# Block 1's queries, keys and scores moved into the first turn, and the second turn reordered, in an eight-block attention and expert kernel

### What is the reference?

```python
x = x + tanh(g_xattn[0]) * attention(layernorm(x), keys and values: ctx_2048 and the layer's own)   # wq, wk, wv, wo
x = x + tanh(g_ffn[0])   * ternary_ffn(layernorm(x))                # silu(x w1) * (x w3) @ w2, weights -1, 0, +1 times a scale
x = x + tanh(g_xattn[1]) * recurrence(k=layernorm(x), v=ctx_2048)   # decayed running sums along each sequence, a quotient
x = x + tanh(g_ffn[1])   * experts(layernorm(x))                    # 2 shared + 8 routed hidden chunks, top 2 of 8
```

### What does the change do?

Block 1's rows are loaded ahead of the other weights, their statistics are taken after block 0's, and they are normalised to `x3` while block 0's queries are formed. Their transposes go through the two `sums` banks after block 0's scores, with high and low parts in `zm_h` and `zm_l`; block 1's queries and keys are formed after block 0's attention product, where 30 products of ones become 2 and another 10 become 6. Block 1's scores and softmax come at the first turn's end. The low parts of the gate weights move from the start of the second turn into the first turn's feed-forward, and three pieces of the up weights to the start of the second. In the second turn the order on every engine is new: the values come before the recurrence's keys, the recurrence's divisions between the feed-forward's chunks, and its output's transposes (`z3T`) behind the last chunk. The diff is cut: left out are the counting of semaphores (`shared`, `norm`), new semaphores, and the choice of the tile that block 1's products read.

```diff
 
-SECOND = [("A", "ctxT0"), ("A", "ctxT1"), ("A", "z0T0"), ("A", "z0T1"), ("A", "q0"), ("A", "q1"), ("A", "k0"), ("A", "k1"),
-          ("W", "z2T0"), ("W", "z2T1"), ("A", "u0"), ("A", "u1"), ("A", "v0"), ("A", "v1")] + TRANSIT[TRANSIT.index(("A", "scores")):]
-
-APART = [("A", "ctxT0"), ("A", "ctxT1")]
+APART = [("A", name) for name in ("ctxT0", "ctxT1", "z0T0", "z0T1", "k0", "k1")]
+
+
+def opening_uses():
+
+    def uses(turn, stage, *names):
+        return [(turn, (stage, name)) for name in names]
+    attention = ("z0T0", "z0T1", "q0", "q1", "k0", "k1", "u0", "u1", "v0", "v1", "scores", "pT", "wo0", "wo1")
+    return (uses(0, "A", *attention) + uses(1, "A", "q0", "q1") + uses(0, "A", "z1T0", "z1T1") + uses(1, "A", "ctxT0", "ctxT1", "scores")
+            + uses(1, "A", "u0", "u1", "v0", "v1") + uses(1, "W", "z2T0", "z2T1") + uses(1, "A", "pT", "wo0", "wo1", "z1T0", "z1T1")
+            + uses(1, "W", "yT0", "yT1", "z3T0", "z3T1", "route", "logits"))
+
+
+OPENING = opening_uses()
 
 CHUNKS = [("M", c) for c in range(10)] + [("A", c) for c in range(6)]
...
                 sp.dma_start(route_w[:, :, 0:E], router.rearrange("(k p) e -> p k e", p=P)).then_inc(route_in, 16)
-                sp.wait_ge(bn_done["A"], 1)
-                sp.dma_start(attention_rows(Turn(1, NB, True)), x_rows[1]).then_inc(x_in, 16)
...
                     if not first:
-                        sp.wait_ge(rstd_done["A"], t.count("A", 2, 0))
+                        sp.wait_ge(rstd_done["A"], t.count("A", 2, 1 if t.second else 0))
                     sp.dma_start(ctx_row, ctx_rows[t.i]).then_inc(ctx_row_in, 16)
                     if not first and not t.second:
                         sp.wait_ge(sums_free, t.before(SUMS))
                         sp.dma_start(xa[:], x_rows[t.i]).then_inc(x_in, 16)
                 if first:
+                    sp.dma_start(attention_rows(Turn(1, NB, True)), x_rows[1]).then_inc(next_x_in, 16)
                     other_weights()
                 if t.on["M"]:
...
+            def next_z_T(t):
+
+                pe.wait_ge(z_done["A"], t.norm("A", 1))
+                pe.wait_ge(first_ctx_free, KH)
+                for h in range(KH):
+                    for r in range(NT):
+                        last = nc.tensor.transpose(sums[h][:, r * P:(r + 1) * P], x3[:, r, h * P:(h + 1) * P], ident[:])
+                    last.then_inc(next_z_full, 1)
+
             def z_T(t, stage, which, source, n):
-                pe.wait_ge(z_done[stage], t.count(stage, 2, n))
+                pe.wait_ge(z_done[stage], t.norm(stage, n))
                 for h in range(KH):
                     turn_rows(t, stage, f"{which}{h}", source, h)
 
@@ -547,27 +576,32 @@
                                      start=False, stop=True, skip_group_check=True).then_inc(full, 1)
 
             def q_and_k(t):
-                wait_taken(pe, t, "A", "z0T0", "z0T1", claims=("A", "q0"))
+                if t.second:
+                    pe.wait_ge(next_z_free, KH)
+                else:
+                    wait_taken(pe, t, "A", "z0T0", "z0T1", claims=("A", "q0"))
+                z_h, z_l = own_parts(t)
                 for w, name in enumerate("qk"):
                     if t.fixed and t.i == 0:
                         weights_split(f"w{name}")
                     for m in range(KH):
-                        bank, full = claim(t, "A", f"{name}{m}")
+                        bank, full = (sums[m], next_k_full) if t.second and w else claim(t, "A", f"{name}{m}")
                         cols = slice(m * P, (m + 1) * P)
                         for k in range(KH):
                             last = split_product(bank[:], (qkv_h[:, w, k, cols], qkv_l[:, w, k, cols]),
-                                                 (za_h[:, k], za_l[:, k]), k == 0, k == KH - 1)
+                                                 (z_h[:, k], z_l[:, k]), k == 0, k == KH - 1)
                         last.then_inc(full, 1)
 
             def values(t):
                 if t.fixed and t.i == 0:
                     weights_split("wv")
+                z_h, z_l = own_parts(t)
                 for pair in range(2):
                     bank, full = claim(t, "A", f"v{pair}")
                     for r in range(2):
                         rows_ = slice((2 * pair + r) * P, (2 * pair + r + 1) * P)
                         for k in range(KH):
-                            last = split_product(bank[:, r * D:(r + 1) * D], (za_h[:, k, rows_], za_l[:, k, rows_]),
...
             def scores(t):
-                wait_taken(pe, t, "A", "k0", "k1", claims=("A", "scores"))
+                if t.second:
+                    pe.wait_ge(next_k_free, KH)
+                else:
+                    wait_taken(pe, t, "A", "k0", "k1", claims=("A", "scores"))
...
                 if first:
-                    keep_clock(10)
+                    next_z_T(t1)
+                    keep_clock(6)
                 probs_T(t)
                 m_down(4)
...
                 if first:
-                    keep_clock(30)
-                z_T(t, "A", "z1T", za_row, 2)
+                    keep_clock(2)
+                    q_and_k(t1)
+                z_T(t, "A", "z1T", x3 if first else za_row, 2)
                 m_up(9)
                 m_down(7)
...
                 if first:
-                    z_T(t1, "A", "z0T", za_row, 1)
+                    scores(t1)
                 if w:
                     route(t)
...
                         down(t, ("A", c - 2))
-                q_and_k(t)
-                keys_T(t)
                 context_out(t)
                 values(t)
-                scores(t)
-                keep_clock(10)
+                keys_T(t)
                 probs_T(t)
                 keep_clock(3)
                 attend(t)
                 keep_clock(30)
                 z_T(t, "A", "z1T", za_row, 2)
                 keep_clock(6)
-                f_up(0)
+                for c in range(4):
+                    f_up(c)
                 y_T(t)
-                f_up(1)
-                f_up(2)
-                f_up(3)
+                f_up(4)
+                f_up(HC - 1)
                 z_T(t, "W", "z3T", zw_row, 2)
-                f_up(4)
+                down(t, ("A", HC - 2))
                 route(t)
-                f_up(HC - 1)
+                down(t, ("A", HC - 1))
                 logits_T(t)
-                down(t, ("A", HC - 2))
-                down(t, ("A", HC - 1))
 
             def closing(t):
...
                                          sums[h][:].rearrange("p (t n) -> p t n", t=NT), ACT.Copy).then_inc(first_ctx_free, 1)
+
+            def next_z_high(t, h):
+                act.wait_ge(next_z_full, h + 1)
+                nc.scalar.activation(zm_h[:, h], sums[h][:], ACT.Copy).then_inc(za_h_set, 1)
+
+            def next_keys():
+                for m in range(KH):
+                    act.wait_ge(next_k_full, m + 1)
+                    nc.scalar.activation(keys[:, m, :, 0:4:3], sums[m][:].rearrange("p (t q s) -> p t q s", t=NT, q=2),
+                                         ACT.Copy).then_inc(next_k_free, 1)
 
             def context_high(t, *which):
...
                     first_context_T()
+                    normalise(t1, "A", 1, attention_rows(t1), x3, rstd_w, shift_w)
                     context_high(t, 0)
...
                 m_high(4)
+                if first:
+                    next_z_high(t1, 0)
                 softmax(t)
+                if first:
+                    next_z_high(t1, 1)
                 m_chunk(5, high=False)
                 probs_T(t)
                 if first:
                     keep_context(t)
                     high("down")
+                    high("gate")
+                    queries(t1)
                 m_chunk(6)
-                normalise(t, "A", 2, xa, za_row, rstd_a, shift_a)
+                normalise(t, "A", 2, xa, x3 if first else za_row, rstd_a, shift_a)
                 m_chunk(7)
                 m_chunk(8)
                 high_parts(t, "A", "z1T", za_h, za_h_set)
                 if first:
-                    high("gate")
+                    next_keys()
                 m_chunk(9)
                 if m:
...
                 if first:
-                    normalise(t1, "A", 1, attention_rows(t1), za_row, rstd_a, shift_a)
+                    context_high(t1)
                 if w:
                     high_parts(t, "W", "z3T", zm_h, zm_h_set)
...
                 if first:
-                    high_parts(t1, "A", "z0T", za_h, za_h_set)
-                    context_high(t1)
+                    softmax(t1)
                 if w:
                     route(t)
...
                 rows = attention_rows(t)
-                queries(t)
-                own_keys(t, 0)
+                context_out(t)
                 normalise(t, "W", 1, x2, zw_row, rstd_w, shift_w)
-                own_keys(t, 1)
+                values(t)
                 key_weights(t)
-                context_out(t)
```

(107 more changed lines are left out.)

### What does the profiler show before the change?

One profiled execution on the slowest core, in us unless ns is written; L12 is line 12 of the kernel. 1 busy time (PEld: TensorE's weight loads), 2 busy tenths in 40 slices (PEclk: granted clock), 3 DMA queues, 4 the chain that ended last, 5 costly groups with the idle time before them and its releaser, 6 DMA issues.

```text
span 721.4 us, 13038 instructions
## 1 busy us (share of the span) xinstructions
PE 694.7 (96%) x4540; PEld 593.5 (82%) x4540; DVE 527.4 (73%) x989; ACT 372.9 (52%) x712; POOL 357.1 (49%) x364
## 2 busy tenths in 40 slices
PE   8998898999999999999999999999999999999996
PEld 7787777888888887898878888888878888787885
DVE  4776988767878577776877678784877678798532
ACT  5765526754475446753376535754367534633231
POOL 2114313735538264554538265463637355396364
PEclk9999999999999999999999999999999999999999
DMA  8700000201111102210111011110113010011121
GB/s 289 195 30 1 1 30 1 90 15 44 59 36 61 25 30 60 74 29 29 49 53 59 15 44 58 59 44 15 29 58 88 15 44 29 16 59 45 60 68 49
DMA packets 31875, 37.04 MB, mean 51 GB/s; under 512 B 2958, under 2 KB 23140, under 8 KB 31844
## 3 DMA queue, kind: packets, MB, share of 16 engines
q1 hardware_dynamic: 31844, 36.63, 16.5%
HBM read 32.30 MB, written 4.33 MB: 51 GB/s over the span
## 4 chain that ended last, share of the span: by engine, by line
PE 79%; DVE 9%; POOL 5%; issue 3%; ACT 2%; DMA 1%; POOLq 0%; DVEq 0%; ACTq 0%
PE gate_ps L513 19%; PE sums L513 18%; PE up_ps L513 17%; PE transit L513 11%; PE transit L505 4%; PE up_ps L481 3%; PE transit L630 2%; POOL hid_l L1262 2%; POOL act_sb L1271 2%; PE transit L610 2%; DVE wk L1573 1%; PE transit L654 1%; DVE gate_l L1385 1%; ACT hid_h L1030 1%; DVE wk L1557 1%
## 5 line engine op out<-in xcount | busy, mean ns | idle before, releaser
L1262 POOL TENSOR_TENSOR hid_l<-act_sb,hid_h 128x512 fp32r<-128x512 f32 x120 | 162.7, 1356 | 180.4 <-ACT hid_h L1030 180.4
L1538 DVE SCALAR_TENSOR_TENSOR act_sb<-act_sb,gate_ps 128x512 f32<-128x512 f32 (+1 forms) x128 | 86.5, 676 | 108.4 <-ACT act_sb L1012 108.2
L1030 ACT ACTIVATE hid_h<-act_sb 128x512 fp32r<-128x512 f32 (+1 forms) x128 | 80.4, 628 | 96.6 <-POOL act_sb L1271 76.7
L1271 POOL TENSOR_TENSOR act_sb<-act_sb,late 128x512 f32<-128x512 f32 x64 | 94.3, 1473 | 53.6 <-DVE act_sb L1540 48.3
L513 PE MATMUL sums<-down_h,hid_h 128*128 128x256 f32 x320 | 91.4, 286 | 3.8 <-POOL hid_l L1262 3.8
L513 PE MATMUL sums<-down_l,hid_h 128*128 128x256 f32 x320 | 90.3, 282 | 0.0
L513 PE MATMUL sums<-down_h,hid_l 128*128 128x256 f32 x320 | 90.2, 282 | 0.0
L1540 DVE TENSOR_TENSOR act_sb<-act_sb,up_ps 128x512 f32<-128x512 f32 x120 | 82.4, 687 | 4.1
L1012 ACT ACTIVATE act_sb<-gate_ps 128x512 f32<-128x512 f32 x80 | 47.2, 590 | 70.7 <-PE up_ps L513 60.9
L513 PEld LDWEIGHTS sums<-down_h,hid_h 128*128 128x128 f32 x320 | 60.6, 189 | 8.2 <-issue 5.0
L513 PEld LDWEIGHTS sums<-down_l,hid_h 128*128 128x128 f32 x320 | 60.8, 190 | 2.0
(11 more groups left out here) (214 smaller groups left out, 1712.7 us busy)
## 6 DMA issues: line engine op xcount, KB each, us to landing
late<-combine_rows SPq DMA_DIRECT2D x64, 256.0 KB, 3.1
ctx_tok<-in_ctx SPq DMA_DIRECT2D x8, 512.0 KB, 4.0
xa<-in_x SPq DMA_DIRECT2D x7, 512.0 KB, 3.5
out_x<-late SPq DMA_DIRECT2D x7, 512.0 KB, 3.2
wk<-in_L_ffn_w SPq DMA_DIRECT2D x2, 682.0 KB, 7.6
down_raw<-in_L_ffn_w_down SPq DMA_DIRECT2D x1, 1024.0 KB, 8.4
gate_raw<-in_L_ffn_w_gate SPq DMA_DIRECT2D x2, 512.0 KB, 7.0
up_raw<-in_L_ffn_w_up SPq DMA_DIRECT2D x2, 512.0 KB, 5.9
```

The costliest lines, as they stand in the source:

```text
L1030: nc.scalar.activation(hid_h[0:n, pos], act_sb[0:n, pos], ACT.Copy).then_inc(hid_h_set, 1)
L1262: nc.gpsimd.tensor_tensor(hid_l[:, pos], act_sb[:, pos], hid_h[:, pos].bitcast(F32), ALU.subtract).then_inc(hid_l_set, 1)
L1271: nc.gpsimd.tensor_tensor(act_sb[:, pos], act_sb[:, pos], comb_sb[:, pos], ALU.mult).then_inc(weighted, 1)
L1538: nc.vector.scalar_tensor_tensor(mine, mine, 1.0, gate_ps[pos][0:hidden_rows(chunk)], ALU.add, ALU.mult).then_inc(gated_one, 1)
```

### What were the times without the change?

| what | value |
|---|---|
| time, median of 3 runs (us) | 723.83 (722.88 to 723.88) |
| profiled execution (us), its span | 723.37, 721.4 |
| PE busy, weight loads | 694.7 us (96%), 593.5 us |
| DVE busy | 527.4 us (73%) |
| ScalarE (ACT) busy | 372.9 us (52%) |
| GpSimd (POOL) busy | 357.1 us (49%) |
| granted PE clock | full in all 40 slices |
| chain of waits, share of the span | PE 79%, DVE 9%, POOL 5%, ACT 2% |

### Did it help?

The edit cost 1.4% of the run time.

| | before | changed |
|---|---|---|
| time, median (us) | 723.58 (722.88 to 723.88, 4 runs) | 733.25 (732.36 to 735.29, 4 runs) |
| ratio to before | | 1.0141, 95% interval 1.0122 to 1.016 |
| span of the profiled execution (us) | 721.4 | 730.4 |
| mean granted PE clock | 1.00 | 0.988 |

What follows compares the result with a forecast made beforehand. TensorE was taken to bound from the third turn on, so the gain is that turn's earlier first expert product. First turn +1, mid-turn -8, turn's end +5 gave -2 us: 721.8 us, range 717.5 to 725.5.

Steps and rivals of the forecast that it cites:

- what is given back at the turn's end: End of the second turn: most of the 8 us gained in mid-turn is lost again, +5 us in the sum.
- the attention product at 80.5 us: Second turn: block 1's attention product starts near 80.5 us, at 88.5 before; values still formed and copied first.
- the third turn 2 us earlier than before: Third turn's start: 2 us earlier than before, with the last chunk's down product near 120 us.
- the first turn's 1 us: First turn: ends about 1 us later, from ScalarE's added copies and VectorE's fuller feed-forward.
- the divisions between the gates: Second turn's end: the recurrence's four divisions and quotients between the gates make VectorE pace the chunks; no separate size.
- the serial tail: Behind the second turn's last chunk: output's transposes, norm, copy, low parts and routing product follow one another; no separate size.
- its strongest way to be wrong: TensorE waits in the tail and second turn's head, clock falls, third turn late: about 727 us; slower by over 0.2%, 0.22.
- VectorE and the serial path bound the second turn: Second turn: bound by VectorE, busy 47.5 of 53.9 us, and scores-to-feed-forward serial path, not TensorE.
- the queries and keys cost TensorE nearly nothing: First turn: block 1's queries and keys, 5.7 us, replace 60 products of ones filling 6.96 us, so nearly free.
- gained in mid-turn: Middle of the second turn: 8 us gained by the attention product's earlier start.

Runs made afterwards that it cites:

- the first fillers: Changed kernel with products of ones in TensorE's second-turn waits (20, 6, 24, 30, 10 and 8): 736.55 us, 1.0184 of before.

### Why was the prediction wrong?

A gain of 2 us was forecast, 721.8 us with a range to 725.5; the kernel took 733.25 us, 9.7 us more than before.

**The main cause** is the new order of the second turn, with the waits of TensorE that it opened and left unfilled, and not the work moved out of that turn. With the moved work in the first turn, the old order in the second and 34 more products of ones in it than the changed kernel has, the kernel took 723.16 us, the same as before within its uncertainty; the new order costs the 10.1 us between that and 733.25. Two kernels split this sum. With the new order and products of ones that just fill its waits, so that the granted clock stays at 1.00, it took 726.63 us: about 3.5 us are the order at full clock, and about 6.6 us come through the lost clock (4.9 of them can be followed in the start times of the second turn). With the changed head of the second turn and the old order of its second half (divisions ahead of the gates, the output's transposes ahead of the last chunks) it took 725.01 us, 8.2 us less. The two overlap, as 6.6 and 8.2 are together more than 10.1: the old second half lost clock too (0.57 in the mean from 100 to 108 us), and yet took 19.5 us from the quotient's transposes to the third turn, for 19.7 before at full clock. So there the loss seems to have cost little, as it fell where TensorE had other work and slack; that is read from the start times and was not tried by itself.

The mechanism: VectorE works almost without a gap from 95.75 to 116.6 us, and what it does first decides which chain is late. The change put three gates ahead of the recurrence's second quotient, so that quotient's transposes moved from 103.02 to 111.99 us, although block 1's feed-forward began 4.10 us earlier. Five chunks' products stood behind them on TensorE before, and the third turn started 19.7 us later; now only two did, and it still started 18.7 us later, because the recurrence's own path is serial: its addition, statistics, factors, norm, transposes, low parts and routing product follow one another, and little other work is left to fill them. That path is 15.7 us at full clock and was 14.8 us with the swap on GpSimd described below. The kernel with the old second half had 19.5 us there (103.98 to 123.48), with four chunks' products in it. So the 9 us by which the quotient came later reached the third turn almost whole (7.9 us).

**The step that failed** is the size of what is given back at the turn's end. The forecast had the attention product at 80.5 us and the third turn 2 us earlier than before, and gave back 5 us between them (6.0 by these two marks, since the 80.5 us already hold the first turn's 1 us, which the sum adds once more). Measured between the same two products it was 13.0 us (47.2 for 34.2): 1.0 up to the first feed-forward product and 12.0 behind it (34.7 for 22.7). The forecast named the divisions between the gates and the serial tail; it did not count what they cost. Three things were left out of its size, and they overlap:

- TensorE waited 3.76 us for the quotient and 3.27 us for the norm, and within about 1 us of its next product the granted clock stood at 0.50. The forecast had this only as its strongest way to be wrong, with about 727 us. With the waits filled and the clock at 1.00, 4.9 us came back by the start times: 1.9 us before the first feed-forward product and 3.0 us behind it. The lost clock is part of what the order costs: the clock was full in all 40 slices before, and the change both opened the waits and took out products of ones. By the page "TensorE: Matmul & The Clock Gate" of the Trainium skill, section "What's actually happening", the default state of the clock is throttled and activity releases it; the trace agrees, with 1.00 in every slice before, where products of ones filled the long waits, and 0.50 behind the two waits just named, which nothing filled.
- GpSimd makes the row factors of the recurrence's output behind the fourth chunk's low part. VectorE's statistics were complete at 116.6 us, the factors at 121.6. With the two swapped on GpSimd the kernel took 729.26 us, 4.0 us less. By the start times the output's transposes came 3.0 us sooner behind the quotient's, and the path behind them was 0.9 us shorter, where the clock now held at 1.00.
- VectorE's operations slow down beside GpSimd's. The second quotient took 1.78 us where the first took 0.69, and the addition at 101.75 us took 1.77 where its like at 93.31 took 0.72, each with a low part running on GpSimd. With the old second half, where no low part fell on them, the two took 0.69 and 0.74 us.

**What was right, and what was off by less.** That VectorE and the serial path bound the second turn, not TensorE, holds. That the queries and keys cost TensorE nearly nothing in the first turn holds too: from block 0's attention product to its first feed-forward product it took 11.52 us for 11.50. The products of ones that they replaced were 30 and not 60, as each leaves two records, but their 6.96 us were read rightly. The end of the first turn was forecast 1 us later and came 2.4 us later (the last down product at 68.55 for 66.11); 1.65 us of that were there at block 0's first feed-forward product, where ScalarE had normalised block 1 ahead of block 0's query copies and waited 2.35 us for its factors. The attention product was forecast near 80.5 us and started at 83.45; at full clock it started at 81.29. So 5.1 us were gained in mid-turn and not 8.

**Why the move alone brings nothing.** It takes 7.26 us of low parts from the head of VectorE's second turn, but VectorE can use only 1.95 of them: with the old order it idled 5.54 us until the recurrence's weights were there, and started its key scans at 77.50 us for 79.45. It lost these 1.95 us at once, as the scans took 4.31 us for 2.36: GpSimd weighed the recurrence's inputs beside them, which before it did beside the low parts. So the value scans started at 81.74 us, as before. The attention product came 0.5 us earlier than before (88.06 for 88.52), and from the first feed-forward product on the turn was as long as before to 0.01 us.

Not settled: how the 8.2 us of the second half split between the divisions' place and the place of the output's transposes, since only the two together and the GpSimd swap were tried; what products of ones in its waits would bring the kernel with the old second half; what the place of three pieces of the up weights at the turn's head is worth by itself; and the 1.1 us that the changed kernel lost behind the third turn's start (599.7 us to the end for 598.6).

### What carries over to other kernels?

Where one engine serves two chains, forecast for each chain when its last operation on that engine ends, and add what follows it serially; interleaving by turns delays the chain with the longer rest, here 15 to 20 us of rest behind the quotient. Work taken off a busy engine's head is worth only what the engine can start earlier: look at what its next operation waits for. Look also at what a neighbouring engine did beside the moved work: what follows now meets it instead (the key scans, 4.31 us for 2.36). Count every new wait of TensorE twice, once as a wait and once as products that may run at half clock behind it, and when filling such a wait count its length in the time of one filler, since a filler that is too long delays the chain itself (736.55 us for 726.63).

### What did the runs show of the hardware that was not expected?

A float32 product of 128x128 ones leaves two records in the trace and takes about 0.23 us (48 records in 5.63 us, 60 in 6.86 us), so "x60" stands for 30 products; taking it for 60 made the first fillers twice too long (736.55 us for 726.63).

In front of the recurrence's keys PE idled 2.25 us in three kernels with the same instructions up to there. In the changed kernel and in the one with the GpSimd swap the clock fell behind that wait, in the one with the old second half it stayed at 1.00; the attention product took 2.90, 3.31 and 1.95 us. The same wait may or may not cost the clock. Ten runs of the kernel with the old second half fit this: four with a mean clock of 0.995 took 723.18 to 724.15 us, six with 0.990 or 0.991 took 724.97 to 726.24.

The pair of key scans on VectorE took 4.33 us in the changed kernel, where GpSimd weighed the inputs for 2.8 us of it, and 2.36 us in the kernel before; one low part of the gate weights took 1.77 us beside GpSimd where three together had taken 1.89 us while GpSimd was mostly idle:

```profile
57.30 1.89 DVE L1430 TENSOR_TENSOR gate_l<-gate_raw,gate_h 128x512 fp32r<-128x512 f32 x3
...
63.51 1.77 DVE L1430 TENSOR_TENSOR gate_l<-gate_raw,gate_h 128x512 fp32r<-128x512 f32 x1
...
79.51 4.33 DVE L1603 TENSOR_TENSOR_SCAN wk<-fades,wk 128x520 f32<-128x520 f32 x2 [3.22 <-ACT wk L1033]
```

The 7.26 us that stood at the head of VectorE's second turn before the change are five such pieces; GpSimd worked beside them from 72.19 to 75.16 and from 76.11 to 78.98 us. At the rate of the three pieces five would take 3.2 us, an estimate, so more than half of their cost was their neighbour's. By the page "SBUF — State Buffer" of the Trainium skill, section "Who interferes with whom", a VectorE instruction with two SBUF inputs contends with a GpSimd instruction that reads SBUF, and one of the two waits; the trace agrees, as the gates, which read one operand from PSUM, took 0.63 to 0.69 us throughout the second turn.
